# Where TensorE spreads B of the next state: in front of a half block, or behind it

## What was changed

In each state's turn of the plan the first half block now stands in front of the spread of B of the next state, and the other half blocks, where there are any, stay behind it. Where `PACE` is 0 the order is as before. The order of every other engine's stages is the same as before.

```diff
@@ -298,9 +298,10 @@
         go(("scan", t))
         if t > 0:
             go(("m", t - 1), ("sum", t - 1))
+        halves(min(1, int(PACE[t])))
         if t + 1 < B * NS:
             go(("spread_b", t + 1))
-        halves(int(PACE[t]))
+        halves(max(0, int(PACE[t]) - 1))
         if at[0] == 2 * limit[0]:
             half()
         go(("spread_c", t))
```

## What the kernel has to compute

```python
def step(h, inp):
    dt_t, B_t, C_t, x_t = inp
    A_bar = jnp.exp(dt_t[..., None] * A[None, :, None, :])
    h = A_bar * h + (dt_t * x_t)[..., None] * B_t[:, :, None, :]
    y_t = jnp.einsum('bhdn,bhn->bhd', h, C_t)
    return (h, y_t)
...
h = jax.nn.gelu(h, approximate=False)
expert_out = jnp.einsum('bsef,efd->bsed', h, w2) + b2
out = jnp.einsum('bse,bsed->bsd', gate_probs, expert_out)
...
x = x + s * g
```

## Baseline

| | before |
|---|---|
| time, median of 3 (lowest to highest) | 930.43 us (926.28 to 935.97) |
| the profiled execution: its own time, its span | 924.83 us, 923.0 us |
| TensorE matmul busy | 672.8 us (73%) |
| VectorE busy | 636.0 us (69%) |
| ScalarE busy | 465.8 us (50%) |
| GpSimd busy | 469.3 us (51%) |
| states (first to last `bx`) | 269.3 to 893.1 us |
| last `down` product of a block | 812.0 us |

### Its profile

The page is one execution under the profiler, slowest core; times in us unless marked ns, Lnnn a source line. Parts: engine busy times, 40 slices in busy tenths (PEclk is TensorE's granted clock), DMA queues, the critical chain, the costliest instruction groups (busy, mean ns, idle before and its releaser), DMA issues.

```text
span 923.0 us, 13580 instructions
## 1 busy us (share of the span) xinstructions
PE 672.8 (73%) x3700; PEld 555.2 (60%) x3700; DVE 636.0 (69%) x1411; ACT 465.8 (50%) x987; POOL 469.3 (51%) x405
## 2 busy tenths in 40 slices
PE   3867987999377889597775879995598697953311
PEld 2767886899346766486554657873486575731100
DVE  5556345411249996589578969888387995986974
ACT  1423644455356667262726576763558847533202
POOL 2465156002653336527777722776666462267672
PEclk9779998999669999689986989998698989865555
DMA  5133355678456457212662735563574754513120
GB/s 156 56 107 116 92 172 174 196 242 257 120 159 185 145 163 202 72 37 82 181 172 79 237 110 170 175 186 124 183 206 138 235 159 127 169 49 83 48 60 23
DMA packets 87874, 130.25 MB, mean 141 GB/s; under 512 B 12532, under 2 KB 63605, under 8 KB 87798
## 3 DMA queue, kind: packets, MB, share of 16 engines
q1 hardware_dynamic: 54786, 95.03, 34.7%
q10 hardware_dynamic: 24820, 17.56, 5.9%
q0 software_dynamic: 8192, 16.79, 5.9%
HBM read 83.20 MB, written 29.36 MB: 122 GB/s over the span
## 4 chain that ended last, share of the span: by engine, by line
PE 26%; DVE 22%; POOL 21%; issue 17%; ACT 7%; DMA 4%; SPq 2%; DVEq 0%; ACTq 0%; POOLq 0%
PE PH L686 9%; PE PY L696 8%; POOL rows_in L1075 7%; POOL y L1108 7%; POOL xin L1097 4%; DVE hb L1420 4%; DVE hb L1430 3%; DVE hb L1415 3%; PE GX L611 2%; POOL abar L1097 2%; PE GM L668 2%; ACT abar L947 1%; PE GM L635 1%; POOL nTs L1097 1%; ACT hid L867 1%
## 5 line engine op out<-in xcount | busy, mean ns | idle before, releaser
L1108 POOL TENSOR_TENSOR y<-y,hb 128x512 f32<-128x512 f32 x120 | 155.1, 1292 | 165.6 <-DVE hb L1430 163.0
L867 ACT ACTIVATE hid<-PH,wst 128x256 f32<-128x256 f32 x368 | 151.1, 471 | 149.9 <-PE PH L686 147.6
L696 PE MATMUL PY<-wst,hid 128*128 128x128 f32 x1472 | 195.4, 290 | 17.2 <-DVE yb L1329 17.2
L696 PEld LDWEIGHTS PY<-wst,hid 128*128 128x128 f32 x1472 | 190.4, 206 | 23.6 <-issue 16.8
L1075 POOL DMA_INDIRECT rows_in<-xr,slot x128 | 137.2, 1072 | 117.2 <-issue 71.4
L686 PE MATMUL PH<-xgT,wst 128*128 128x256 f32 x736 | 192.2, 408 | 3.9 <-ACT xgT L853 3.5
L1420 DVE TENSOR_TENSOR_SCAN hb<-abar,hb 128x512 f32<-128x512 f32 x128 | 170.9, 1335 | 0.7
L686 PEld LDWEIGHTS PH<-xgT,wst 128*128 128x128 f32 x736 | 148.5, 208 | 28.6 <-issue 7.1
L718 PE MATMUL PB<-bc,pick 128*128 128x512 f32 x128 | 75.2, 588 | 110.6 <-DVE hb L1415 108.0
L1097 POOL DMA_INDIRECT xin<-rows_out,yslot x96 | 107.6, 1121 | 56.2 <-issue 52.3
L718 PEld LDWEIGHTS PB<-bc,pick 128*128 128x128 f32 x128 | 27.7, 216 | 151.4 <-DVE hb L1415 131.0
(11 more groups left out here) (197 smaller groups left out, 1025.4 us busy)
## 6 DMA issues: line engine op xcount, KB each, us to landing
wst<-in_ew SPq DMA_DIRECT2D x92, 578.0 KB, 4.3
bc<-hl SPq DMA_DIRECT2D x128, 128.0 KB, 2.7
xg<-rows_in SPq DMA_DIRECT2D x92, 128.0 KB, 3.2
rows_out<-yb ACTq DMA_DIRECT2D x92, 128.0 KB, 3.3
rows_in<-zero SPq DMA_DIRECT2D x36, 128.0 KB, 5.8
rows_in<-xr,slot POOLq DMA_INDIRECT x128
xres<-in_x ACTq DMA_DIRECT2D x8, 256.0 KB, 3.4
x<-xres ACTq DMA_DIRECT2D x8, 256.0 KB, 3.4
```

Of the source, the lines that this page charges most:

```text
L696: last = pe.matmul(PY[:, j * P:(j + 1) * P], hid[m % 2][c][:, j * P:(j + 1) * P], w_second(w, c), start=c == 0, stop=c == C - 1)
L867: last = act.activation(hid[m % 2][c][:, :], PH[h][:, i * BLOCK:(i + 1) * BLOCK], ACT.Relu if layer0(m) or m not in ORD else ACT.Gelu, bia ...
L1108: pool.tensor_tensor(y[b % 2][:, :], y[b % 2][:, :], hb[t % HST][:, :], ALU.add).then_inc(y_sum, 1)
```

## Forecast, written ahead of the run

While states are scanned, VectorE was taken as nearest its limit, with TensorE and GpSimd holding it up at times. Shorter `down` waits and later B, -13 + 8, gave about -5 us: 930.4 becomes 925 us, between 911 and 938 us.

## On the chip

The edit cost 1.7% of the run time.

| | before | after |
|---|---|---|
| time, median (lowest to highest) | 933.13 us of 4 runs (926.28 to 935.97) | 947.36 us of 4 runs (944.97 to 951.27) |
| ratio, with its 95% interval | 1 | 1.0168 (1.0096 to 1.0239) |
| span of the profiled execution | 923.0 us | 946.5 us |
| TensorE busy | 672.8 us | 678.3 us |
| VectorE busy | 636.0 us | 637.7 us |

The account below looks back on a forecast made before the run.

Parts of the forecast that it names:

- a late B would cost 7 to 10 us: VectorE before `bx`: B comes 1.9 us later at 10 places, perhaps half losing nearly all of it; 7 to 10 us back.
- TensorE's idle time in front of B would be filled, by 45 us: TensorE before the spread of B: moved half blocks fill 45 us of about 61 us of waits for `bx`.
- half of VectorE's wait for the `down` products would go, 13 us: VectorE waiting for TensorE's `down` products: with TensorE's work done earlier, half of 26.7 us goes, 13 us.
- the wait for GpSimd's `y` would stay: VectorE waiting for GpSimd's `y` while states are scanned: its 34.7 us stay.
- The strongest way to the other side: TensorE late, nothing won from `down` waits, 10 late spreads cost 1.9 us each, 19 us: 949 us; slower by over 1%: 0.18.

## Looking back

### Why the prediction was wrong

The forecast was a small gain, 5 us to 925 us, with a range up to 938 us. The measured time was 947.36 us, 1.7% slower than before (ratio 1.0168, 1.0096 to 1.0239).

**The main cause.** TensorE now makes half a block (half of the products of an expert block) before it spreads B (the short product from which VectorE makes `bx`, the step input of the next state), also where it comes to that spread late and VectorE has nothing left but to multiply by that B. VectorE's idle time for B rose from 22.5 us in 10 waits to 60.4 us in 23, and 58.1 us of it lie in the 49 "late" states, those in which the plan gives TensorE a product for PSUM bank `GM` (step sizes, projection, ranks, router logits) shortly ahead of B. With the half block moved in only eight late states the kernel took 938.45 us, 0.94% more than before (0.58 to 1.31%). With the half block left where it was and a filler that waits for nothing in those eight places it took 933.93 us, 0.58% more (0.23 to 0.93%). The filler was shorter, 17.1 us in all against 23.5 us. So work in front of the late spreads alone makes a clear part of the loss.

**That a late B would cost 7 to 10 us: this is the step that failed.** The wait for B grew by 37.9 us. Two things were wrong in how I counted.

- I took the number of places from the 10 waits for B that the profile of before shows. A wait is shown only for what came last. At state 21 of the kernel before, VectorE waited 5.22 us for GpSimd's `y`; after, it waited 6.84 us for B in the same place. At 14 more states, 20 among them, there was no wait at all before, and the half block was enough to make B the last. These 15 places hold 20.1 of the 37.9 us. Near misses are not in a list of waits; they must be read from the order of starts, as the distance from the end of the spread to the `bx` that uses it. In the trace of before that distance was under 1.9 us, without a wait for B, at 21 of the 97 states in which the change moved a half block, and 13 of these waited for B after it. Among the late states it was 11 of 13, among the others 2 of 8.
- I took 1.9 us for each, the half block at full clock, and the full price at only half of the places. At the ten places that the profile of before had shown, the waits grew by 17.8 us together. At the eight late states named above, the time in the trace after from the start of the half block to that of B was 2.25 to 3.6 us, 2.9 us on average. One reason is the clock. The busy times at state 25 of the kernel after show it; the columns are start:end, length, busy time and number of instructions of TensorE, its weight loads, VectorE, ScalarE and GpSimd, then the granted clock (0.50), DMA share and GB/s:

```profile
397.00:404.50 7.50, 6.73 (x25) 6.13 (x25) 2.67 (x5) 0.84 (x2) 2.04 (x2) 0.50 0.31 71
```

TensorE had been idle for 6.48 us before it, and these are the rows of the same place, the router logits, the half block, and B:

```profile
397.77 3.56 PE L644 MATMUL GM<-cols,xT 128*128 128x8 f32 x16 [6.48 <-DVE hl L1408]
401.18 3.76 PE L687 MATMUL PH<-xgT,wst 128*128 128x256 f32 x8
404.38 0.99 PE L719 MATMUL PB<-bc,pick 128*128 128x512 f32 x1
```

The granted clock is 0.50, the lower of the two levels (1.2 GHz of 2.4), and the half block takes 3.2 us from its start to that of B. VectorE waited 5.74 us there, where it had waited 2.32 us before: 3.4 us more for one place. The Trainium skill, "TensorE: Matmul & The Clock Gate", under "HAM oscillation — how this bites in real kernels", describes idle gaps that bring the clock down in the middle of a kernel; this case's rows agree, with 6.48 us of idle time in front of this stretch at 0.50. The kernel before had the lower clock at this place too, with its half block behind B where it held nothing up:

```profile
390.81 3.55 PE L643 MATMUL GM<-cols,xT 128*128 128x8 f32 x16 [3.72 <-DVE hl L1407]
394.22 0.77 PE L718 MATMUL PB<-bc,pick 128*128 128x512 f32 x1
394.79 3.62 PE L686 MATMUL PH<-xgT,wst 128*128 128x256 f32 x8
```

So the price could have been read before: where TensorE has been held up, the half block took 3.6 us and not 1.9 us. The same stands in the stretch of before from which I took the 1.9 us: its first half block, behind a wait of 2.98 us, took 3.62 us. Over the whole span the granted clock did not change (0.847 before, 0.850 after).

**That TensorE's idle time in front of B would be filled, by 45 us: wrong as idle time saved.** The wait in front of B fell by 31.5 us, from 108.0 to 76.5 us; about 40 us lie behind the last block and stayed. But the half blocks, moved ahead, now meet waits of their own. Before, from 262 us on (total us, times, longest):

```profile
PE PY L696 <- DVE yb L1329: 4.9, 7, 1.4
...
PE PH L686 <- ACT xgT L853: 3.5, 2, 1.8
```

and after:

```profile
PE PY L697 <- DVE yb L1330: 18.3, 15, 4.4
...
PE PH L687 <- ACT xgT L854: 15.0, 5, 5.7
...
PE PY L697 <- DVE sy L1330: 8.4, 5, 3.8
```

That is 8.4 us before and 41.7 us after, 33.3 us more: the idle time was moved and not filled. From the first `bx` to the last TensorE stood idle 163.5 of 623.8 us before and 180.7 of 645.8 us after.

**That half of VectorE's wait for the `down` products would go, 13 us: right in size.** It fell by 11.7 us, from 29.2 to 17.5 us. Whether earlier products or a later VectorE did this was not isolated; with the filler, which makes no product earlier, it fell by 3.8 us. That the wait for GpSimd's `y` would stay was right too: 34.7 us before, 33.3 us after.

**What of the loss lies elsewhere.** The half block in front in only the 48 states without such a product cost 1.13% (0.50 to 1.76%). The waits of that half block alone, without its work, cost nothing measurable there (ratio 0.9996, 0.9957 to 1.0035), and 0.38% (0.05 to 0.71%) in all 97 states. In the trace with the 48 moved, VectorE's wait for B grew by 11.9 us. The longest new one, 5.96 us, is at state 80, where the half block first waited 3.25 us for ScalarE and then ran at about half its usual speed; it stands in part for a wait of 3.55 us for `down` products in the trace of before. Larger steps came at two states whose B had no moved half block in front: 4.0 us at state 88, where C was late, and 3.7 us at state 69, where the ranks ran at a granted clock of 0.50. That waits and length add up in these 48 states, and shift what comes behind, fits these numbers, but no run isolates it, and this part stays open. The parts do not add up plainly either: 48 free and 49 late states give 1.13% each, together more than the 1.68% of both, by less than their intervals.

**The strongest way to the other side that was named** ("TensorE is late and not early, each of the 10 late spreads costs the full 1.9 us", 949 us) came near the measured time, and in part by luck. At the 10 places it names the waits did grow by 17.8 us, near its 19 us, as seven of them grew by 0.7 to 5.1 us and two went. But 20.1 us came from 15 other places, and it was the shorter wait for the `down` products, which it had as nothing, that paid for a part of them.

The Trainium skill, "Perfetto Trace Analysis", under "Optimization Strategies", says that in general the matrix engine is to be kept as highly used as possible. Here TensorE waited 31.5 us less for `bx`, but it was busy for 72% of the span after and 73% before, so the shorter wait was no higher use, and the kernel became 1.7% slower. While the states were scanned, from 269 to 893 us of the kernel before, VectorE was busy for 510.2 us and TensorE for 460.3 us.

### What to carry to other kernels

For this kernel, and as advice to try in others: a short product that feeds the engine on the critical path belongs in front of long work on the engine that makes it, even if that engine then idles. Here 31.5 us less idle time in front of B came back as waits elsewhere, and each half block in front of a late spread was in large part paid by the scans. Before moving work ahead of such a product, measure from the timeline how long before its use it ends, state by state, and not from the list of waits. And look at what stands in front of both: where an engine has just been held up by others is where the order behind it matters, and eight places of 97 can carry over half of the cost (0.94 of 1.68% here, by the middle of the intervals).

### What the runs showed that was not expected

- A chain through three engines closed on itself: `bx`, then VectorE's `hl`, the products of TensorE in `GM` with ScalarE's `parts` between them, the half block, B, and the next `bx`. At state 21 of the changed kernel one turn took 9.8 us (363.86 to 373.69 us), and VectorE worked in only the first 3.0 us of it.
- One wait stood in for another. With the half block in front in eight states VectorE waited 29.5 us longer for B, and 12.0 us less for `y`, so that a third and more of the growth was no loss. The span of that trace grew by 18.4 us.
- The clock in one place is not a property of the kernel. At the ranks in front of state 16, the profile with eight half blocks moved has a granted clock of 0.54 from 340 to 348 us, that with 49 moved 1.00, and that of before 1.00, though nothing earlier than that stretch differs between the kernel before and that with eight moved. Against before, `bx` of state 16 fell back by 5.5 us with eight moved, and by 1.8 us with 49. So a part of what a single trace shows at one state is chance of that execution; the medians of ten runs are what the 0.94% and 0.58% rest on.
